# A mixture of experts in a graph network: rows moved by the experts instead of by the router

**Profile.** The page is one execution under the profiler, slowest core; times in us unless marked ns, Lnnn a source line. Parts: engine busy times, 40 slices in busy tenths (PEclk is TensorE's granted clock), DMA queues, the critical chain, the costliest instruction groups (busy, mean ns, idle before and its releaser), DMA issues. The chain is left out here.

```text
span 5890.3 us, 78278 instructions
## 1 busy us (share of the span) xinstructions
PE 3832.4 (65%) x15820; PEld 3000.5 (51%) x15821; DVE 2080.5 (35%) x5322; ACT 1910.4 (32%) x4743; POOL 2996.7 (51%) x2623
## 2 busy tenths in 40 slices
PE   2666666666586089999435555666755566665798
PEld 1555555555475068888333444454534444544665
DVE  4444444555365211111242222223522222226433
ACT  1222222222243022222133333333533333336432
POOL 1888888888600600000327777777077777760000
PEclk9777788888795599999777788888877878886699
DMA  6666666666640255555223333333133333330000
GB/s 211 89 88 89 88 88 88 88 88 88 123 187 0 89 203 184 187 187 183 83 82 101 102 102 101 102 101 96 42 102 102 102 102 102 102 93 0 14 20 20
DMA packets 381616, 591.93 MB, mean 100 GB/s; under 512 B 62834, under 2 KB 304283, under 8 KB 379748
## 3 DMA queue, kind: packets, MB, share of 16 engines
q0 software_dynamic: 198960, 354.71, 29.3%
q1 hardware_dynamic: 176086, 230.08, 11.8%
q10 hardware_dynamic: 6510, 6.47, 0.3%
HBM read 405.49 MB, written 186.09 MB: 100 GB/s over the span
## 5 line engine op out<-in xcount | busy, mean ns | idle before, releaser
L631 POOL DMA_INDIRECT T<-h_rows,segment_sum_idx x1568 | 1538.4, 981 | 680.7 <-issue 395.4
L667 PE MATMUL bank<-T 128*128 128x256 f32 x3904 | 1237.0, 480 | 807.1 <-PEq L66 806.7
L667 PEld LDWEIGHTS bank<-T 128*128 128x128 f32 x3904 | 914.8, 243 | 1128.9 <-issue 968.2
L419 POOL DMA_INDIRECT node_sums<-T,scattered_sum_idx x784 | 1216.8, 1552 | 309.8 <-issue 219.0
L647 ACT ACTIVATE T<-T,segment_sum_edge 128x256 f32<-128x256 f32 x1568 | 668.0, 496 | 1169.7 <-DMA T<-h_rows,segment_sum_idx 1169.7
L484 PE MATMUL bank<-X,T 128*128 x1952 | 624.4, 477 | 88.2 <-PEq L66 85.5
L478 PE MATMUL bank<-T 128*128 128x128 f32 x1952 | 352.1, 337 | 448.8 <-PEq L66 448.8
L694 DVE TENSOR_TENSOR A<-A,bank 128x256 f32 x488 | 204.9, 420 | 1101.6 <-DVEq L66 1101.3
L484 PEld LDWEIGHTS bank<-X,T 128*128 128x128 f32 x1952 | 458.5, 247 | 184.0 <-issue 108.8
L478 PEld LDWEIGHTS bank<-T 128*128 128x128 f32 x1952 | 310.7, 239 | 462.4 <-issue 457.5
L1687 POOL DMA_INDIRECT T<-ys_rows,combine_ring x100 | 99.0, 990 | 846.5 <-ACT combine_ring L1698 816.3
(11 more groups left out here) (266 smaller groups left out, 4526.8 us busy)
## 6 DMA issues: line engine op xcount, KB each, us to landing
T<-in_L_ffn_W SPq DMA_DIRECT2D x52, 1024.0 KB
A<-in_L_ffn_W SPq DMA_DIRECT2D x52, 1024.0 KB, 7.4
T<-src_lanes SPq DMA_DIRECT2D x196, 128.0 KB, 3.2
T<-h_rows,segment_sum_idx POOLq DMA_INDIRECT x1568, 2.7
node_sums<-A POOLq DMA_DIRECT2D x3, 6528.0 KB, 33.9
A<-node_sums SPq DMA_DIRECT2D x36, 512.0 KB, 5.3
xs_rows<-A SPq DMA_DIRECT2D x1, 14848.0 KB, 38.6
T<-xs_rows SPq DMA_DIRECT2D x52, 256.0 KB, 2.7
```

Of the source, the lines that this page charges most:

```text
L419: pool.indirect_dma_start(c.sum_dram[at % COPIES], bass.IndirectOffsetOnAxis(ap=idx[:, h % LR, j:j + 1], axis=0), msg[:, h % LR * G + j, : ...
L631: pool.indirect_dma_start(msg[:, h * G + j, :], None, c.h_dram, bass.IndirectOffsetOnAxis(ap=idx[:, h, j:j + 1], axis=0)).then_inc(landed[ ...
L667: mm = pe.matmul(acc[s][:, 0:D], hot[:, s, j, :], msg[:, h * G + j, :], start=(j == 0), stop=(j == G - 1))
```

**Old kernel.**

- three runs, median (lowest to highest): 5890.41 us (5883.26 to 5895.05)
- the profiled execution, its own time: 5892.06 us
- its span: 5890.3 us
- busy: PE, DVE, ACT, POOL: 65%, 35%, 32%, 51% of the span
- granted clock of TensorE, mean: 0.819
- graph sum of layer 1, `scattered_sum`: to about 1592 us
- `summed_product`, `norm_product`, `norm_to_rows`: 1592 to 1812 us
- `router`: 1812 to 2067 us
- `expert_ffn`: 2067 to 2871 us
- `combine`: 2871 to 3011 us
- `message_rows`: 3011 to 3100 us
- the rest, from `segment_sum` on: 3100 to 5890 us

**Computes.**

```python
# x = x + L0_ffn(layernorm(x))
logits = xt @ Wr + br
top_p, top_idx = top_k(softmax(logits), 2)
weights = top_p / top_p.sum(-1)
xn = (xt - mu) * rsqrt(var + eps)
xe = xn * ln_g[e] + ln_b[e]
h = gelu(xe @ W1[e] + b1[e])          # 256 -> 1024, for each expert e
y = h @ W2[e] + b2[e]                 # 1024 -> 256
out = sum over the two picks of weights * y[picked expert]
# x = x + L1_gnn(layernorm(x)), which begins with
h = relu(layernorm(x) @ c1_w1 + c1_b1)   # message rows, then gathered along the edges
```

**Change tried.** The rows are no longer sorted into a table by the router. Instead the router writes the normalized rows in token order to `xn_rows` (50 activations on ACT into `A`, five plain DMAs of ten tiles), and makes two lists over all 112 x 128 slots: for each slot which token row to read (`in_idx`) and which row of `y2_rows` to write (`out_idx`). `y2_rows` has an area of spare rows for slots without a token and behind it two areas in token order, one for each rank (first and second pick). The lists come from a product: for each of 100 columns of picks (50 tiles, two ranks) DVE makes a one-hot matrix of the slot's lane (128 x 128) and one of the slot's column (128 x 112), scaled by the number that the slot shall hold, in batches of five with three buffers; PE sums the 100 products in one bank.

In the experts' stage POOL gathers each tile's rows by two indirect DMAs and scatters its results by two more; SP loads only weights and parameters. `combine` and the first `message_rows` become one stage, `combine_message`: SP loads the results of both ranks in token order in five parts of 6, 10, 10, 12 and 12 tiles; DVE adds them, takes the statistics and finishes them part by part; ACT normalizes, copies and applies the relu; PE turns and multiplies and adds the bias by a product with a row of ones. The zero fill and the ten-buffer loops go.

```diff
-DUMP = MT * TOK
-XS_ROWS = DUMP + 4 * P
+SPARE = MT * TOK
+TOKEN_ROWS = NB * P
+COLS = SPARE // P
...
-def finish_stats(dve, act_go, act_done, c, v):
...
+def finish_stats(dve, act_go, act_done, c, v, at=slice(0, NB)):
...
+    st, mean, var, rstd = c.st[:, at], c.mean[:, at], c.var[:, at], c.rstd[:, at]
...
-            pool.memset(zeros, 0.0).then_inc(blank, 1)
...
-            sp.dma_start(c.xs_dram.rearrange("(p n r) d -> p n (r d)", p=P, r=share),
-                         zeros[:, None, :].to_broadcast([P, XS_ROWS // P // share, share * D])).then_inc(filled, 16)
-            skipped = c.ys_dram[STEPS_MIN * SLOTS_FFN * TOK:MT * TOK, :]
-            sp.dma_start(skipped.rearrange("(p r) d -> p (r d)", p=P),
-                         zeros[:, 0:skipped.shape[0] // P * D]).then_inc(filled, 16)
...
+def token_rows(c, k):
+
+    return c.y2_dram[SPARE + k * TOKEN_ROWS:SPARE + (k + 1) * TOKEN_ROWS, :]
...
-    SLOTS = 10
+    HB, HR = 5, 3
+    XC = 10
...
+                tokens = c.xn_dram.rearrange("(p t) d -> p (t d)", t=NB)
+                for q in range(NB // XC):
+                    sp.wait_ge(x_ready, q + 1)
+                    at = slice(q * XC * D, (q + 1) * XC * D)
+                    sp.dma_start(tokens[:, at], flat(c.A)[:, at]).then_inc(x_out, 16)
+                for k in range(2):
+                    y = token_rows(c, k).rearrange("(p t) d -> p t d", t=NB)
+                    sp.dma_start(y[REST:P, FULL:NB, :], c.A[REST:P, FULL:NB, :]).then_inc(x_out, 16)
+                    sp.dma_start(y[0:REST, FULL + 1, :], c.A[0:REST, FULL + 1, :]).then_inc(x_out, 16)
+                sp.wait_ge(x_out, 16 * (NB // XC + 4))
...
-                def scatter(s):
-                    take(pool, x_ready[s])
-                    for i in range(2):
-                        pool.indirect_dma_start(c.xs_dram, bass.IndirectOffsetOnAxis(ap=ring[:, s, i:i + 1], axis=0),
-                                                xr[:, s, :], None).then_inc(scattered[s], 16)
-                with pool.Fori(0, NB // SLOTS):
-                    for s in range(SLOTS):
-                        scatter(s)
-                for s in range(SLOTS):
-                    pool.wait_ge(scattered[s], 32 * (NB // SLOTS))
...
+            if moe:
+                act.wait_ge(scale2_ready, 1)
+                for t in range(NB):
+                    ins = act.activation(c.A[:, t, :], c.X[:, t, :], ACT.Identity,
+                                         bias=shift2[:, t:t + 1], scale=scale2[:, t:t + 1])
+                    if t % XC == XC - 1:
+                        ins.then_inc(x_ready, 1)
...
+                for q in range(n2 // HB):
+                    r = q % HR
+                    take(pe, hot_ready[r])
+                    for u in range(HB):
+                        n = q * HB + u
+                        mm = pe.matmul(c.ps[6][:, 0:COLS], hot_slot[r][:, u, :], hot_tile[r][:, u, :],
+                                       start=(n == 0), stop=(n == n2 - 1))
+                    mm.then_inc(listed[r] if q >= n2 // HB - HR else hot_free[r], 1)
...
+                chain(dve, dve.scalar_tensor_tensor(shift2[:], c.mean[:], -1.0, scale2[:], ALU.mult, ALU.mult), v)
+                dve.sem_inc(scale2_ready, 1)
...
-                chain(dve, dve.scalar_tensor_tensor(first, real, float(i * 2 * P), pad_at, ALU.mult, ALU.add), v)
-                chain(dve, tt(idx[:, :, i], idx[:, :, i], first, ALU.add), v)
-            chain(dve, dve.tensor_copy(c.slot[:], idx[:]), v)
...
+            chain(dve, dve.tensor_copy(idx_i[:], idx[:]), v)
+            ts(lane_i[:], idx_i[:], P - 1, None, ALU.bitwise_and).then_inc(v, 1)
+            ts(idx_i[:], idx_i[:], P.bit_length() - 1, None, ALU.logical_shift_right).then_inc(v, 1)
+            take(dve, v, 2)
+            dve.tensor_copy(lane[:], lane_i[:]).then_inc(v, 1)
+            dve.tensor_copy(column[:], idx_i[:]).then_inc(v, 1)
+            take(dve, v, 2)
+
+            for i in range(2):
+                dve.scalar_tensor_tensor(value[:, :, i], row_of[:], float(i * TOKEN_ROWS), idx[:, :, i],
+                                         ALU.add, ALU.subtract).then_inc(v, 1)
+                dve.scalar_tensor_tensor(column[:, :, i], column[:, :, i], 1.0, real, ALU.add, ALU.mult).then_inc(v, 1)
+            take(dve, v, 4)
+            chain(dve, ts(column[:], column[:], -1.0, None, ALU.add), v)
+
+            for q in range(n2 // HB):
+                r, at = q % HR, slice(q * HB, (q + 1) * HB)
+                if q >= HR:
+                    take(dve, hot_free[r])
+                tt(hot_slot[r], c.iota[:][:, None, :].to_broadcast([P, HB, P]), bcast(both(lane)[:, at], P), ALU.is_equal)
+                for u in range(HB):
+                    n = q * HB + u
+                    ins = ts(hot_tile[r][:, u, :], tiles[:], both(column)[:, n:n + 1], both(value)[:, n:n + 1], ALU.is_equal, ALU.mult)
+                ins.then_inc(hot_ready[r], 1)
...
-            def send(t, s):
-                dve.tensor_copy(ring[:, s, :], c.slot[:, bass.ds(t, 1), :].rearrange("p t i -> p (t i)")).then_inc(v, 1)
-                norm_tile(dve, xr[:, s, :], c, t, scale2).then_inc(v, 1)
-                take(dve, v, 2)
-                dve.sem_inc(x_ready[s], 1)
...
+            for r in range(HR):
+                take(dve, listed[r])
+            chain(dve, dve.scalar_tensor_tensor(full[:], c.ps[6][:, 0:COLS], 0.25, slots[:], ALU.add, ALU.add), v)
+            dve.tensor_copy(c.out_idx[:], full[:]).then_inc(v, 1)
+            ts(over[:], full[:], float(SPARE + TOKEN_ROWS), -float(TOKEN_ROWS), ALU.is_ge, ALU.mult).then_inc(v, 1)
+            take(dve, v, 2)
+            chain(dve, ts(full[:], full[:], -float(SPARE), 0.0, ALU.add, ALU.max), v)
+            chain(dve, tt(full[:], full[:], over[:], ALU.add), v)
+            chain(dve, dve.tensor_copy(c.in_idx[:], full[:]), v)
...
-                sp.dma_start(xs[s], c.xs_dram[bass.ds(i * TOK, TOK), :].rearrange("(t p) d -> p t d", p=P)).then_inc(slot_in[s], 16)
...
-            def store(q, s):
-                take(sp, y_done[s])
-                sp.dma_start(c.ys_dram[bass.ds((q * SLOTS + s) * TOK, TOK), :].rearrange("(t p) d -> p t d", p=P),
-                             ys[s]).then_inc(y_out[s], 16)
...
+            with sp.Fori(1, last_step(sp) + 1) as q:
...
+                    take(sp, weights_free[s])
+                    load(q * SLOTS + s, s)
+
+        @block.gpsimd
+        def _(pool):
+            def gather(s):
+                take(pool, in_ready[s])
+                for t in range(2):
+                    pool.indirect_dma_start(xs[s][:, t, :], None, c.xn_dram,
+                                            bass.IndirectOffsetOnAxis(ap=ring_in[:, s, t:t + 1], axis=0)).then_inc(rows_in[s], 16)
+
+            def scatter(s):
+                take(pool, y_done[s])
+                for t in range(2):
+                    pool.indirect_dma_start(c.y2_dram, bass.IndirectOffsetOnAxis(ap=ring_out[:, s, t:t + 1], axis=0),
+                                            ys[s][:, t, :], None).then_inc(y_out[s], 16)
...
+            with pool.Fori(0, last) as q:
+                for s in range(SLOTS):
+                    scatter(s)
+                    gather(s)
+                    pool.wait_ge(y_out[s], q * 32 + 32)
+                    pool.sem_inc(y_free[s], 1)
...
-                pe.wait_ge(slot_in[s], q * LOADS + LOADS)
+                pe.wait_ge(rows_in[s], q * 32 + 32)
...
+                pe.wait_ge(slot_in[s], q * LOADS + LOADS)
...
+            def index_in(i, s):
+                dve.tensor_copy(ring_in[:, s, :], c.in_idx[:, bass.ds(i * 2, 2)]).then_inc(in_ready[s], 1)
+
+            def result(q, s, more=True):
                 take(dve, y_sum)
+                if more:
+                    index_in((q + 1) * SLOTS + s, s)
...
+                dve.tensor_copy(ring_out[:, s, :], c.out_idx[:, bass.ds((q * SLOTS + s) * 2, 2)]).then_inc(v, 1)
...
+                take(dve, v, 3)
+                if more:
+                    dve.sem_inc(weights_free[s], 1)
...
+    PARTS = ((0, 6), (6, 16), (16, 26), (26, 38), (38, 50))
+    WIDE = 12
...
+            def load(n):
+                lo, hi = PARTS[n]
+                for k in range(2):
+                    rows = token_rows(c, k).rearrange("(p t) d -> p (t d)", t=NB)
+                    sp.dma_start(y[n % 2][:, k, 0:(hi - lo) * D], rows[:, lo * D:hi * D]).then_inc(y_in[n % 2], 16)
...
+            for n in range(2, len(PARTS)):
+                take(sp, y_free[n % 2])
+                load(n)
+            for j in range(NJ):
+                take(sp, stored)
+                sp.dma_start(c.h_dram[j * BLK:(j + 1) * BLK, :].rearrange("(t p) d -> p t d", p=P),
+                             c.A[:, j * 2:j * 2 + 2, :]).then_inc(h_out, 16)
...
+            def normed(j):
+                s = j % 2
+                for n, (lo, hi) in enumerate(PARTS):
+                    if lo == j * 2:
```

(89 more changed lines are left out.)

144 lines of the change are left out of this document (66 added, 78 removed).

**Outcome.** Run time went down by 3.1%.

| | before | changed |
|---|---|---|
| median of 4 runs each, us | 5886.84 | 5705.51 |
| lowest to highest | 5883.12 to 5895.05 | 5699.41 to 5713.28 |
| ratio, 95% interval | | 0.9690, 0.9676 to 0.9703 |
| the profiled execution, us (span) | 5892.06 (5890.3) | 5702.53 (5700.8) |

A forecast was written before the change was run, and what follows sets the result against it. Stages run one behind the other: POOL's issue rate bounds the two row permutations (264 us), PE the experts. -88 + 6 - 103.5 = -185.5 from 5892.06 gives 5706.6; with the median 1.65 lower, 5705 us, range 5672 to 5768.

The forecast's parts named there:

- Term 1: Zero fill in norm_product: dropping the POOL memset and two fills is worth 0, as PE was busy throughout.
- Term 2: Router's end: the scatters, 148.8 us, give way to a list of 47 us plus small operations, 60.6 us; -88 us.
- Term 3: Experts: POOL's gathers and scatters hide behind PE's 14.62 us a tile; scattering the last result adds 6 us.
- POOL's chain: Rival in the experts: scatter, gather and landing set the pace, slower, up to +410 us (6115); chance 0.04.
- Term 4: Combine and message rows fused, plain loads for 100 gathers: 229.5 us become 126, DVE setting the pace; -103.5 us.
- PE stays at the lower level: Rival in the fused stage: bursts with waits keep PE's clock at 0.50, 193 us instead of 126, total 5772; chance 0.10.
- sign of being wrong: Fused stage: a granted clock of 0.5 there was listed among what would show the prediction wrong.

The follow-up runs named there:

- warm start: Changed kernel plus 60 identity products on PE while it waits for the fused stage's first rows; median 5716.44 us, ratio 0.9691 to the kernel before.

**Why the prediction was right, and where it was not.**

- **Term 1** (0) holds: PE's products of `norm_product` start from 1704.0 to 1753.3 without the fill and from 1703.0 to 1752.3 with it.
- **Term 2** (-88; -96.5). The mechanism is as told: DVE paces, PE and ACT hide (the last normalization ends at 1912.4, 12 us before the list begins), the stage ends as after plain work. Small operations and boundary took 12.8 us for 13.2. The mis-sized term is the list, 39.5 us for 47, below its lower bound: the 0.1 for a hand-over and the durations as printed were added up, but like operations overlap; the next starts some 0.08 us before the printed end. Starts, not durations, should have been counted. The cover of 41 + 59 us for ACT and SP counts the 9 us before 1928 twice; 91 is still more than they needed.
- **Term 3** (+6; +3.7). Steady state as told. The first result came 2.6 us sooner (30.7 after the first load, 33.3 before), which the term bounded at 2 and counted at 0; the end took 15.5 us for 14.1, with 12.4 behind the last issue, inside 10.5 to 12.6. The rival "POOL's chain" is refuted, and its price was wrong too: it left out the lead of the gathers, with which a chain of 15.21 us a tile cost nothing. That lead was told as three tiles, 44 us, and measures 31 to 33: a slot's gather waits for the result of its last tile, and PE turns the new one in the middle of the tile before.
- **Term 4** (-103.5; -91.7). Inside its bounds, but the step that failed is "DVE is done at 91, then 6 pairs": DVE did not set the pace. PE did, from its first rows at 20 us on: 38 us at the lower level, where the term counted 4 us for that, and 3.81 us a pair where it had 3.36. DVE was done at 105, with 20 us more of waits for roots than in the run without bias products, where the term had 4. The rival "PE stays at the lower level" came true for 38 of the 137.8 us, but not for its reason, bursts with waits: PE had hardly a gap in them. The prediction's own sign of being wrong, 0.5 in the fused stage, did show. The profile before had no one-row product, and the price was taken from products of 128 rows (0.24 us a pass); with those the mechanism came much as told: the run measured 3.03 a pair, DVE done at 88 and a stage of 115.
- **The Trainium skill** (TensorE: Matmul & The Clock Gate, HAM oscillation — how this bites in real kernels) has bursts parted by waits begin throttled again. The trace agrees: in the warm start a gap of 4 us took the clock from 1.00 to 0.50. The Trainium skill (the same page, Part 1: The HAM clock gate) also lets a PE that stays busy come to full clock. In the warm start PE was busy 10.00 of 10 us at 0.50 (2840 to 2850), by the profile's busy time, so the measurement differs from that rule, and decides.
- That the total was right within 1 us is luck. The list came in 8.5 us short and the fused stage 11.8 long; what was left, with 6 us from stages that did not change, came back because the median lies 3 us above the profiled execution and not 1.65 below.

**What to carry to other kernels.**

Where both sides of a permutation sit on the path, let the engine with idle time (here POOL under PE's products) move the rows, and pay for it with an index list; behind the experts, 75 of the 91.7 us came from plain loads in place of 100 gathers, not from the fusion. A cheap-looking helper product of one row can cost more than its time: give it all rows, or fold the bias into weights and shift. Price a moved chain against the lead of its buffers, not only against the pace of the engine that covers it.

**What was not expected of the hardware.**

PE was held at 0.50 until 31 to 60 us after its first rows, with hardly a gap (but for the 7.56 us of the run with a first part of 2), in five of seven traces with one-row products, and for 4 to 6 us at first in all five without. Why the rise comes so unevenly with them, and what made it early in the two runs with more gathers, stays open. A one-row product also starts its successor later, 0.63 us against 0.43, at the same printed weight load (0.18 and 0.19 us). The load of the successor's weights begins together with its product in the changed kernel, and 0.21 us ahead of it (2861.39 for 2861.60) in the run with all 128 rows:

```profile
2883.78 0.73 PEld L1826 LDWEIGHTS bank<-combine_message_w,combine_message_col 128*128 128x128 f32 x4 [0.33 <-issue]
...
2861.39 0.84 PEld L1826 LDWEIGHTS bank<-combine_message_w,combine_message_col 128*128 128x128 f32 x4
```

Why it isn't ahead behind one row wasn't tried.
